# Masked attention and convolution on eight cores: two query tiles to a context, units taken pair by pair

## The chip, the cores and the metric

The kernel runs on the eight cores of one Trainium2 chip. Each core computes one of the eight batch entries; nothing is exchanged between cores. The time is that of the slowest core, in microseconds on the device.

## The reference, cut

Per core `x` is 512 channels by 1024 places, and the row `cond` of 1024 zeros and ones is at once the mask of the attention and the input that supplies the taps of the convolution.

```python
q      = xt @ Wq.T                       # xt: places x channels; 8 heads of 64
scores = einsum('bhqd,bhkd->bhqk', qh, qh) / 8
logits = (scores * cmask + (1 - cmask) * NEG) * rmask
attn   = softmax(logits)
ctx    = einsum('bhqk,bhkd->bhqd', attn, qh)     # queries, keys and values are the same q
x      = x + transpose(ctx @ Wo.T)
x      = x + conv(x, cond)               # along the channels, causal, 8 taps per place
```

Queries that are masked out get the mean of all values, so only the unmasked places (about half, here never more than 576) need real attention.

## The kernel before

The unmasked places are gathered to the front, and the short program handles 576 of them: five tiles of 128 places, the fifth half full. The other tiles (5, 6, 7) need only a mean row and the convolution. Products that need more than one pass are split into a high part (rounded, on ScalarE) and a low part (the rest), and TensorE adds three products of the parts.

The work is cut into 20 **units**. A unit is one query tile and one pair of heads (128 channels); the first 16 are tiles 0 to 3, the last four, called joint, are the half tile 4, whose two heads share one matmul. `unit(n)` in the kernel before is `divmod(n, PAIRS)`: all four pairs of tile 0, then of tile 1, and so on. The class `Order` writes down by hand, for each unit, the steps of TensorE in order, with the PSUM banks they use (`claim` waits until the step that held the bank before is done with it). The names of the steps are:

- T, Q, V: transposed rows, projection (L1198, in two halves of the columns), values (L1209).
- S: the scores (L1233, L1228 for joint units). Behind them VectorE takes the row maxima (L1585), ScalarE the exponentials with their sums (L1413), one head after the other. S of unit n + 1 waits for the exponentials of unit n, since both use the same banks, and for X.
- X: transposes of the fifth key tile's probabilities (`turn_fifth`, L1174), copied by ScalarE (`copy_fifth`, L1424) in the middle of the next unit's exponentials.
- PA, PV: transposes of the other four key tiles, one per head (L1174), copied by ScalarE (L1420).
- O: the context, probabilities times values (`context`, L1286), two units later.
- R: the reciprocals of the sums spread over the rows (`spread`, L1263), copied by VectorE (L1594). VectorE then multiplies O in place (`normalise`, L1604), ScalarE makes the high part (L1434), VectorE the low part (`low_of_context`, L1611). Only then is O's bank free, and R uses the same bank.
- W: context times Wo (L1299), three matmuls of 512 columns to a pair, `OUTPUT_AT` gives the units. VectorE adds W to the rows (`add_attended`, L1617).
- C: convolution of a tile on TensorE (`convolve_part`, L1318), high parts of the rows first, low parts second. Tiles 0, 2 and half of tile 4 (`TENSOR_TILES`). VectorE convolves tiles 5, 6, 1, 3 and the other half of tile 4, one tap a step (L1638 for the first tap, L1641 for the others); `CONV_BY` says how many steps are to be done by each unit. Tile 7 is done by GpSimd (L1752) with products from ScalarE (L1475).
- MEAN, MB, F: the mean row (L1328, L1336) and the last search for indices (L285).

Every engine runs its instructions strictly in the order written. GpSimd gathers rows (L272), makes the low part of Wo (L1732), adds mean rows and products (`extra`, L1752, in the order of `EXTRAS`), and at the end writes the tiles out (L1716).

Of the kernel before, what the change touches and what calls it, by code (L numbers as in the profile page):

```python
# [38 lines left out]
TENSOR_TILES, POOL_TILES = (0, 2, 4), (7,)  # L39
MEANS_AT, WO_AT, TAPS_AT, ATTENDED_AT = (0, 1), (3, 4), 5, {0: 7, 2: 15}  # L40
OUTPUT_AT = (5, 5, 6, 6), (10, 10, 11, 11), (13, 13, 14, 14), (17, 17, 17, 17)
ADD_AT = 7, 12, 15, 18
TAP_ORDER = (PAD,) + tuple(range(PAD))
CONV_STEPS = [(j, tap) for tap in TAP_ORDER for j in (5, 6)] + [(j, tap) for j in (1, 3, 4) for tap in TAP_ORDER]
CONV_BY = 6 * ((0, 0),) + ((1, 2), (2, 4), (5, 6), (7, 9), (11, 12), (14, 16), (16, 17), (18, 19), (20, 21), (21, 22),
                           (22, 23), (24, 24), (26, 27), (28, 30))
CONV_TAIL = 31, 32
EXTRAS = [(j, None) for j in (0, 5, 6, 1, 7, 2)] + [(7, tap) for tap in range(PAD)] + [(3, None), (4, None)]
SPREAD_AT = 5, 10, 14
MADE = [(j, tap) for j, tap in EXTRAS if j < NT or tap is not None]  # L50
# [408 lines left out]
def path_memory(nc, plan):  # L459
    r = Memory()  # L460
    nq = plan.nq
    with ExitStack() as ctx:
# [16 lines left out]
        r.neg_row = sb("neg_row", [P, 2, TT], F32R)  # L479
    return r  # L480
# [558 lines left out]
def unit(n):  # L1039

    return divmod(n, PAIRS)


def joint(n):

    return n >= (NT - 1) * PAIRS

# [6 lines left out]
def from_column(j):  # L1054

    return D // 2 if j == NT - 1 else 0


class Order:


    def __init__(self):
# [3 lines left out]
                        (("Q", 0, 0), (N_BANK,)), (("Q", 0, 1), (4,)), (("Q", 1, 0), (5,))]  # L1066
        beside = {0: [(("Q", 1, 1), (O_BANK,)), (("V", 0, 0), (N_BANK,)), (("V", 0, 1), (4,))],
                  1: [(("Q", 2, 0), (N_BANK,)), (("Q", 2, 1), (O_BANK,)), (("V", 1, 0), (N_BANK,)),
                      (("V", 1, 1), (4,))],
                  2: [(("Q", 3, 0), (N_BANK,)), (("Q", 3, 1), (4,)), (("V", 2, 0), (N_BANK,)), (("V", 2, 1), (5,)),  # L1070
                      (("MEAN",), (N_BANK,))],
                  3: [(("V", 3, 0), (4,)), (("V", 3, 1), (5,)), (("F",), (4,))],
                  4: [(("MB",), (N_BANK,))],
                  8: [(("C", 0, 0), (N_BANK,))], 9: [(("C", 0, 1), None)],
                  16: [(("C", 2, 0), (N_BANK,)), (("C", 2, 1), None)]}
        for t, units in enumerate(OUTPUT_AT):
            for p, n in enumerate(units):
                beside[n] = beside.get(n, []) + [(("W", t, p), (N_BANK,) if p == 0 else None)]
# [45 lines left out]
def short_memory(nc, m):  # L1124
    r = Memory()
    with ExitStack() as ctx:
# [7 lines left out]
        r.turned, r.fifth = sb("turned", [P, 2, (NT - 1) * P]), sb("fifth", [P, 2, 2, P])  # L1134
        r.ctx_hi, r.ctx_lo = sb("ctx_hi", [P, 2, PAIRS, P], F32R), sb("ctx_lo", [P, 2, PAIRS, P], F32R)
# [23 lines left out]
def short_tensor(nc, pe, m, r, order):  # L1159
# [108 lines left out]
    def context(n):  # L1268
        t, p = unit(n)
        s = claim(("O", n))  # L1270
        if t == 0:
            taken(("V", p, 1))
# [266 lines left out]
def short_vector(nc, dve, m, r, order):  # L1539
# [125 lines left out]
    for n in range(UNITS):  # L1665
# [31 lines left out]
        if n:  # L1697
            copy_spread(n - 1)
# [200 lines left out]
```

## Time and profile before

| | us |
|---|---|
| median of 3 runs | 175.32 (174.4 to 175.38) |
| profiled execution | 173.84 |
| span of its slowest core (core 0) | 172.1 |
| spans of all cores | 168.6 to 172.1 |

The profiled execution lasts 1.74 us longer than the span of its slowest core, from the first to the last instruction. Busy shares are over the span; lines are those of the kernel before unless said otherwise.

### The profile page before, as it was taken

Reading aid. Unit: us, or ns where it says so; the run is one execution under the profiler, and the core shown is the slowest. Engines: PE = TensorE matmul, PEld = TensorE weight load, DVE = VectorE, ACT = ScalarE, POOL = GpSimd, SP = SyncE. Lnnn points to the kernel's source line nnn. Section 1 sums busy time; section 2 is a strip of 40 time slices with the busy share of each in tenths; the row PEclk is TensorE's granted clock in tenths of the full one; section 3 lists DMA queues with packets and bytes.
Section 4 is the critical chain, followed back from the end, with each engine's and each line's share of the span. In section 5 each row is a group of like instructions: output and inputs, shape, how many; then the busy total and the mean of one; then the engine's idle time right before and its main releaser. Section 6 shows DMA issues by size and latency. Waiting matters only on the chain.

```text
span 172.1 us, 3294 instructions; the slowest of 8 cores (168.6 to 172.1 us)
## 1 busy us (share of the span) xinstructions
PE 144.0 (84%) x1214; PEld 109.9 (64%) x1214; DVE 101.0 (59%) x287; ACT 91.3 (53%) x228; POOL 42.0 (24%) x47
## 2 busy tenths in 40 slices
PE   0895999999996989987999999899989994788510
PEld 0463998879465768755777776677767774476410
DVE  6985444381143455698957878677653537743560
ACT  3144229896137257976939677886794512420100
POOL 6271000000002815690221122212246030002010
PEclk9999699999998589999999999999999996557995
DMA  2665899400000510000000000000004130001001
GB/s 59 190 179 127 219 257 321 184 4 2 0 0 4 143 43 4 0 0 4 2 0 4 0 0 4 0 0 6 2 0 184 64 122 2 0 0 65 0 13 65
DMA packets 3575, 9.76 MB, mean 57 GB/s; under 512 B 480, under 2 KB 480, under 8 KB 3552
## 3 DMA queue, kind: packets, MB, share of 16 engines
q1 hardware_dynamic: 2272, 5.25, 10.6%
q0 software_dynamic: 1280, 4.23, 7.9%
q8 instruction: 12, 0.20, 0.4%
q14 instruction: 11, 0.09, 0.2%
HBM read 7.38 MB, written 2.10 MB: 55 GB/s over the span
## 4 chain that ended last, share of the span: by engine, by line
PE 59%; DVE 18%; ACT 12%; issue 4%; DMA 3%; POOL 1%; POOLq 0%; DVEq 0%
PE bank L1286 12%; PE pair L1174 10%; PE bank L1299 8%; PE pair L1233 7%; ACT prob_short L1413 6%; DVE weights_then_rows L1641 5%; PE bank L1318 4%; PE bank L1263 3%; PE pair L1198 3%; DMA xg<-x_rows,token_at 3%; DVE pair L1585 3%; PE bank L1198 3%; PE pair L1228 2%; PE bank L1328 2%; DVE choice L297 2%
## 5 line engine op out<-in xcount | busy, mean ns | idle before, releaser
L1413 ACT ACTIVATE prob_short<-pair,neg_max_short 128x576 f32<-128x576 f32 x36 | 26.5, 736 | 35.7 <-DVE neg_max_short L1585 35.6
L1585 DVE CUSTOM_DVE_ANT_0 pair<-pair,mask_row_short 128x576 f32<-128x576 f32 x36 | 26.7, 780 | 16.5 <-PE pair L1233 13.1
L1174 PE MATMUL pair<-ident,prob_short 128*128 128x128 f32 (+1 forms) x180 | 29.4, 294 | 0.0
L1641 DVE SCALAR_TENSOR_TENSOR weights_then_rows<-xg,weights_then_rows 128x512 f32<-128x512 f32 (+1 forms) x35 | 23.8, 693 | 0.4
L1286 PE MATMUL bank<-turned_short,v_short 128*64 128x128 f32 (+1 forms) x304 | 21.3, 288 | 2.8 <-DVE spread_short L1594 2.8
L1174 PEld LDWEIGHTS pair<-ident,prob_short 128*128 128x128 f32 (+1 forms) x180 | 19.3, 142 | 6.4 <-issue 6.0
L1286 PEld LDWEIGHTS bank<-turned_short,v_short 128*64 128x64 f32 x304 | 16.8, 150 | 6.4 <-DVE spread_short L1594 3.6
L1420 ACT ACTIVATE turned_short<-pair 128x512 f32<-128x512 f32 x36 | 19.5, 592 | 1.2 <-PE pair L1174 1.2
L272 POOL DMA_INDIRECT xg<-x_rows,token_at x8 | 8.1, 1012 | 46.7 <-DVE token_at L305 45.2
L1233 PE MATMUL pair<-q_parts_short 64*128 64x288 f32 x192 | 17.7, 319 | 0.4 <-DVE q_parts_short L1560 0.4
L1752 POOL TENSOR_TENSOR weights_then_rows<-weights_then_rows,x_by_channel 128x512 f32<-128x512 f32 x7 | 9.0, 1279 | 30.8 <-ACT x_by_channel L1475 30.8
L1233 PEld LDWEIGHTS pair<-q_parts_short 64*128 64x128 f32 x192 | 13.9, 193 | 3.8 <-issue 3.1
L1716 POOL DMA_INDIRECT out<-weights_then_rows,token_at x8 | 7.8, 969 | 32.4 <-DVE weights_then_rows L1641 31.4
L1594 DVE COPY spread_short<-bank 128x128 f32<-128x128 f32 x19 | 5.4, 283 | 12.5 <-PE bank L1263 10.1
L1299 PE MATMUL bank<-wo_hi,ctx_hi_short 128*128 128x512 f32 x20 | 9.4, 472 | 1.2 <-DVE ctx_lo_short L1611 1.2
L1263 PE MATMUL bank<-ident,recip_short 128*64 128x128 f32 x64 | 7.3, 307 | 2.7 <-DVE ctx_lo_short L1611 2.7
L1424 ACT ACTIVATE fifth_short<-pair 64x256 f32<-64x256 f32 (+1 forms) x20 | 6.9, 346 | 3.6 <-PE pair L1174 3.6
L1752 POOL TENSOR_TENSOR xg<-xg,x_by_channel 128x512 f32<-128x512 f32 x5 | 6.0, 1198 | 11.1 <-ACT x_by_channel L1475 11.1
L1286 PE MATMUL bank<-fifth_short,v_short 64*64 64x128 f32 (+1 forms) x76 | 8.5, 304 | 0.0
L1299 PE MATMUL bank<-wo_hi,ctx_lo_short 128*128 128x512 f32 x20 | 8.4, 421 | 0.0
L1299 PE MATMUL bank<-wo_lo,ctx_hi_short 128*128 128x512 f32 x20 | 8.4, 418 | 0.0
L1263 PEld LDWEIGHTS bank<-ident,recip_short 128*64 128x64 f32 x64 | 3.3, 138 | 7.8 <-DVE ctx_lo_short L1611 4.2
(137 smaller groups left out, 243.8 us busy)
## 6 DMA issues: line engine op xcount, KB each, us to landing
x_by_channel<-x SPq DMA_DIRECT2D x2, 1024.0 KB, 9.0
weights_then_rows<-wqT SPq DMA_DIRECT2D x1, 1024.0 KB
weights_then_rows<-woT SPq DMA_DIRECT2D x1, 1024.0 KB, 13.4
wo_by_row<-wo SPq DMA_DIRECT2D x1, 1024.0 KB, 15.6
xg<-x_rows,token_at POOLq DMA_INDIRECT x8, 4.2
out<-weights_then_rows,token_at POOLq DMA_INDIRECT x8
mask<-maskT SPq DMA_DIRECT2D x1, 4.0 KB, 2.0
```

The lines of the kernel that those rows point to most:

```text
L272: nc.gpsimd.indirect_dma_start(m.xg[:, j, PAD:ROW], None, m.x_rows, bass.IndirectOffsetOnAxis(ap=m.token_at[:, j:j + 1], axis=0)).then_inc ...
L1174: return nc.tensor.matmul(out, rows, m.ident[:], start=True, stop=True, is_transpose=True)
L1198: last = nc.tensor.matmul(q[:, 0:HALF], w[:, c, p * P:(p + 1) * P], xt[:, c, cols], start=n == 0 and c == 0, stop=n == 2 and c == DC - 1)
L1233: last = nc.tensor.matmul(m.pairs[hh][:, a, 0:HALF], r.q_parts[rows, p, own, t * P:(t + 1) * P], r.q_parts[rows, p, other, keys], **flags)
L1263: last = nc.tensor.matmul(s[hh * DK:(hh + 1) * DK, P:2 * P], r.recip[:, n % 2, hh:hh + 1].to_broadcast([P, DK]), m.ident[:], start=True, s ...
L1286: last = nc.tensor.matmul(out, r.v[rows, p, i * P + hh * DK:i * P + (hh + 1) * DK], probs, start=i == 0, stop=i == NT - 1)
L1299: last = nc.tensor.matmul(w, ct[:, j % 2, p, :], wo[:, p, :], start=p == 0 and n == 0, stop=p == PAIRS - 1 and n == 2)
L1413: nc.scalar.activation(r.prob[:, n % 2, hh, :].rearrange("p (a k) -> p a k", a=2), s[:, :, 0:HALF], ACT.Exp, bias=r.neg_max[:, n % 2, hh:h ...
L1420: taken(nc.scalar.activation(r.turned[:, 1 if key[0] == "PV" else 0, :], made(key), ACT.Copy), key)
L1585: nc.vector.tensor_tensor_reduce(s, s, r.mask_row[:].rearrange("p (a k) -> p a k", a=2), -SCALE, BIG, ALU.add, ALU.min, r.neg_max[:, n % 2 ...
L1641: ins = nc.vector.scalar_tensor_tensor(y, m.xg[:, j, tap:tap + cols], m.xg[:, j, PAD + D + tap:PAD + D + tap + 1], y, ALU.mult, ALU.add)
L1752: ins = nc.gpsimd.tensor_tensor(to, to, more, ALU.add)
```

## The change

- **Order of units.** Units 0 to 7 are now tiles 0 and 1 in turn, pair by pair, units 8 to 15 tiles 2 and 3. The projections Q and the values V, needed two units apart now, spread over units 0 to 5 (they took units 0 to 3).
- **Two tiles to a context.** Units 2g and 2g + 1 form group g. O, R, the copy of R, normalise, the high and the low part are done once for a group, 256 columns wide (R: twice as many matmuls at once). `normalise` writes to a buffer in SBUF, two deep, and O's bank is free as soon as it has. The copies of transposed probabilities get a second buffer.
- **GpSimd makes the low part of the context** (8 instructions of 128x256) for groups 0 to 7, and the low part of tile 4's rows. Its extras follow behind these, by `EXTRAS_BY`.
- **Tile 0's convolution** leaves TensorE (and its copies ScalarE and VectorE) and becomes eight steps on VectorE. Tile 4 is split at column 192 and not 256: TensorE takes 320 columns.
- **W** of tiles 0 and 1 moves to units 6 to 12, of tile 2 to 13 to 18, of tile 3 to 17 and 18; tile 2's convolution goes to unit 19 and the tail.
- `copy_fifth` stays on ScalarE, with a wait on X.

```diff
-TENSOR_TILES, POOL_TILES = (0, 2, 4), (7,)
+TENSOR_TILES, POOL_TILES = (2, 4), (7,)
+LAST_GROUPS = (NT - 1) * PAIRS // 2
+CONTEXTS = LAST_GROUPS + PAIRS
+FIRST_COLUMN = 192
-OUTPUT_AT = (5, 5, 6, 6), (10, 10, 11, 11), (13, 13, 14, 14), (17, 17, 17, 17)
-ADD_AT = 7, 12, 15, 18
+OUTPUT_AT = (7, (6, 8, 9, 10)), (7, (11, 11, 12, 12)), (7, (13, 15, 17, 18)), (5, (17, 17, 17, 18))
+ADD_AT = 11, 13
...
+CONV_BY = 7 * ((0, 0),) + ((0, 2), (2, 5), (5, 9), (9, 12), (14, 16), (17, 20), (20, 24), (24, 26), (28, 30), (31, 32),
+                           (32, 32), (32, 33), (33, 36))
+CONV_TAIL = 38, 40
+EXTRAS = [(j, None) for j in (5, 6, 7, 0, 1, 2, 3, 4)] + [(7, tap) for tap in range(PAD)]
+EXTRAS_BY = 0, 0, 2, 8, 10, 12, 15, 15
...
+MADE_BY = 7 * (0,) + (2, 3, 5, 6, 7, 8, 9, 10, 11, 12) + 3 * (12,)
...
 def unit(n):
 
-    return divmod(n, PAIRS)
+    if joint(n):
+        return NT - 1, n - (NT - 1) * PAIRS
+    return 2 * (n // (2 * PAIRS)) + n % 2, n % (2 * PAIRS) // 2
...
+def units_of(u):
+
+    return [2 * u, 2 * u + 1] if u < LAST_GROUPS else [(NT - 1) * PAIRS + u - LAST_GROUPS]
...
-            if n > 1:
-                row += [(("O", n - 2), (O_BANK,))]
+            if n > 1 and ends_group(n - 2):
+                row += [(("O", group_of(n - 2)), (O_BANK,))]
...
-                    probs, out = turned[rows, hh, :], s[heads, 0:P]
+                    out, probs = s[heads, 0:2 * P], (r.turned[rows, :, hh, i * P:(i + 1) * P]
+                                                     if i < NT - 1 else r.fifth[rows, u % 2, :, hh, :])
...
-            last = nc.vector.tensor_tensor(o[:, 0:P], o[:, 0:P], r.spread[:], ALU.mult)
+            last = nc.vector.tensor_tensor(to, o[:, 0:2 * P].rearrange("p (t q) -> p t q", t=2),
+                                           r.spread[:].rearrange("p (t q) -> p t q", t=2), ALU.mult)
...
+    def low_of_context(u):
+        t, p = unit(units_of(u)[0])
+        if u == 0:
+            pool.wait_ge(m.made["Q"], order.done(("Q", PAIRS - 1, 1)))
+        pool.wait_ge(m.ctx_high, u + 1)
+        nc.gpsimd.tensor_tensor(r.ctx_lo[:, t:t + 2, p, :], r.context[:, u % 2, :, :],
+                                f32(r.ctx_hi[:, t:t + 2, p, :]), ALU.subtract).then_inc(m.ctx_low, 1)
...
-    pool.wait_ge(m.taken["F"], 1)
-    gather(nc, pool, m, len(GROUPS) - 1)
-    for c in range(DC):
-        low_of_wo_chunk(c)
-    for n in range(len(EXTRAS)):
-        extra(n)
-    for j in STORES:
+    for u in range(LAST_GROUPS):
+        low_of_context(u)
+        if u == 0:
+            pool.wait_ge(m.taken["F"], 1)
+            gather(nc, pool, m, len(GROUPS) - 1)
+            for c in range(DC):
+                low_of_wo_chunk(c)
+        if u:
+            for n in range(EXTRAS_BY[u - 1], EXTRAS_BY[u]):
+                extra(n)
+        for j in STORED_BEHIND.get(u, ()):
+            store(j)
+    for j in STORES[:-1]:
         store(j)
+    low_of_attended(NT - 1)
+    store(STORES[-1])
...
-        m.taken["S"], m.taken["O"] = m.exps, m.ctx_low
+        m.taken["S"], m.taken["O"] = m.exps, m.normalised
```

On TensorE, unit 9 of the kernel before stands so: R, X, the scores, a context of 128 columns, PA and PV, and a part of tile 0's convolution.

```order
L1263 MATMUL bank<-ident,recip_short 64x128 x2
L1174 MATMUL pair<-ident,prob_short 64x128 x2
L1233 MATMUL pair<-q_parts_short 128x288 x12
L1286 MATMUL bank<-turned_short,v_short 64x128 x8
L1286 MATMUL bank<-fifth_short,v_short 64x128 x2
L1174 MATMUL pair<-ident,prob_short 128x128 x8
L1318 MATMUL bank<-rows_lo_late,tap_diag_short 128x512 x8
```

In the changed kernel, from PA and PV in unit 10 to those in unit 11 (one line number has become another: L1203 for L1174, L1262 for L1233, L1320 for L1286, L1336 for L1299, L1295 for L1263; `wq_lo` holds the low part of the context):

```order
L1203 MATMUL pair<-ident,prob_short 128x128 x8
L1336 MATMUL bank<-wo_hi,ctx_hi_short 128x512
L1336 MATMUL bank<-wo_hi,wq_lo 128x512
L1336 MATMUL bank<-wo_lo,ctx_hi_short 128x512
L1295 MATMUL bank<-ident,recip_short 64x128 x4
L1203 MATMUL pair<-ident,prob_short 64x128 x2
L1262 MATMUL pair<-q_parts_short 128x288 x12
L1320 MATMUL bank<-turned_short,v_short 64x256 x8
L1320 MATMUL bank<-fifth_short,v_short 64x256 x2
L1203 MATMUL pair<-ident,prob_short 128x128 x8
```

An even unit has lost its context, an odd one has one twice as wide, and the convolution is gone from here.

On GpSimd, the stretch between the low parts of Wo and the first product of tile 7 stands so in the kernel before:

```order
L1732 TENSOR_TENSOR wo_lo<-weights_then_rows,wo_hi 128x512 [waits wo_high] x4
L1752 TENSOR_TENSOR xg<-xg,x_by_channel 128x512 [waits extra_made,taken_MB]
L1752 TENSOR_TENSOR xg<-xg,mean_row 128x512 x2
L1752 TENSOR_TENSOR xg<-xg,x_by_channel 128x512 [waits extra_made]
L1752 TENSOR_TENSOR xg<-xg,mean_row 128x512
L1752 TENSOR_TENSOR xg<-xg,x_by_channel 128x512 [waits extra_made]
```

And so in the changed one (L1788 is the low part of a context, L1821 an extra):

```order
L1801 TENSOR_TENSOR wo_lo<-weights_then_rows,wo_hi 128x512 [waits wo_high] x4
L1788 TENSOR_TENSOR wq_lo<-context_short,ctx_hi_short 128x2x128 [waits ctx_high] x2
L1821 TENSOR_TENSOR xg<-xg,mean_row 128x512 [waits taken_MB]
L1821 TENSOR_TENSOR xg<-xg,mean_row 128x512
L1788 TENSOR_TENSOR wq_lo<-context_short,ctx_hi_short 128x2x128 [waits ctx_high]
L1821 TENSOR_TENSOR xg<-xg,mean_row 128x512
L1821 TENSOR_TENSOR xg<-xg,x_by_channel 128x512 [waits extra_made] x5
L1788 TENSOR_TENSOR wq_lo<-context_short,ctx_hi_short 128x2x128 [waits ctx_high]
```

The extras now stand behind the low parts of groups 2 and 3, which are made in units 7 and 9.

On TensorE, the end of the kernel before, from the last context on (L1318 is the convolution of tile 4's half):

```order
L1286 MATMUL pair<-turned_short,v_short 64x64 x8
L1286 MATMUL pair<-fifth_short,v_short 64x64 x2
L1299 MATMUL bank<-wo_hi,ctx_hi_short 128x512
L1299 MATMUL bank<-wo_hi,ctx_lo_short 128x512
L1299 MATMUL bank<-wo_lo,ctx_hi_short 128x512
L1318 MATMUL pair<-rows_hi_late,tap_diag_late 128x256 x8
L1318 MATMUL pair<-rows_lo_late,tap_diag_late 128x256 x8
```

And the end of the changed one, from the last context on (L1358 is the convolution, the first of tile 2):

```order
L1320 MATMUL pair<-turned_short,v_short 64x64 x8
L1320 MATMUL pair<-fifth_short,v_short 64x64 x2
L1358 MATMUL pair<-rows_lo_late,tap_diag_short 128x512 x8
L1336 MATMUL bank<-wo_hi,ctx_hi_short 128x512
L1336 MATMUL bank<-wo_hi,wq_lo 128x512
L1336 MATMUL bank<-wo_lo,ctx_hi_short 128x512
L1336 MATMUL bank<-wo_hi,ctx_hi_short 128x512
L1336 MATMUL bank<-wo_hi,wq_lo 128x512
L1336 MATMUL bank<-wo_lo,ctx_hi_short 128x512
L1358 MATMUL pair<-rows_hi_late,tap_diag_late 128x320 x8
L1358 MATMUL pair<-rows_lo_late,tap_diag_late 128x320 x8
```

Half of tile 2's convolution now stands between the last context and the last two pairs of W. In the kernel before TensorE goes from the last context straight to the last pair of W.

## Rows read from the trace of the kernel before

**Rows 1.** The page: busy time by engine, and the granted clock of 40 slices.

```profile
PE 144.0 (84%) x1214; PEld 109.9 (64%) x1214; DVE 101.0 (59%) x287; ACT 91.3 (53%) x228; POOL 42.0 (24%) x47
...
PEclk9999699999998589999999999999999996557995
```

**Rows 2.** VectorE's rows in time: maxima of unit 6, maxima of unit 16.

```profile
71.30 0.77 DVE L1585 CUSTOM_DVE_ANT_0 pair<-pair,mask_row_short 128x576 f32<-128x576 f32 x1 [1.03 <-PE pair L1233]
...
127.26 0.77 DVE L1585 CUSTOM_DVE_ANT_0 pair<-pair,mask_row_short 128x576 f32<-128x576 f32 x1 [0.75 <-PE pair L1228]
```

**Rows 3.** The chain that ended last: unit 9 with a convolution, unit 10 with W.

```profile
88.32 0.99 PE pair L1233 x12
89.31 1.39 PE bank L1286 x20
90.70 1.02 PE pair L1174 x8
91.72 1.88 PE bank L1318 x8
93.60 0.37 PE bank L1263 x4
93.97 0.34 PE pair L1174 x2
...
97.71 1.41 PE bank L1299 x6
...
140.54 0.90 PE bank L1286 x20
```

**Rows 4.** The same chain in unit 12, which has neither W nor convolution.

```profile
105.33 1.00 PE pair L1233 x10
106.36 0.77 DVE pair L1585
...
108.32 0.71 ACT prob_short L1413 x2
...
109.23 0.30 DVE ctx_lo_short L1611
109.58 0.44 PE bank L1263 x4
```

**Rows 5.** Groups by line and shape: VectorE's taps of 512 columns.

```profile
L1641 DVE SCALAR_TENSOR_TENSOR weights_then_rows<-xg,weights_then_rows 128x512 f32<-128x512 f32 x28 | 20.4, 744 | 0.1
```

**Rows 6.** In time, unit 7: VectorE, and GpSimd's extras beside it.

```profile
72.97 1.12 DVE L1638 TENSOR_SCALAR weights_then_rows<-xg,last_tap 128x512 f32<-128x512 f32 x1
74.16 0.29 DVE L1611 TENSOR_TENSOR ctx_lo_short<-bank,ctx_hi_short 128x128 fp32r<-128x128 f32 x1
74.37 1.99 DVE L1568 CAST last_queries_short<-q_parts_short 64x128 fp32r<-64x128 f32 x2
...
73.76 1.28 POOL L1752 TENSOR_TENSOR xg<-xg,x_by_channel 128x512 f32<-128x512 f32 x1
```

**Rows 7.** VectorE in time: the same two kinds of instruction without GpSimd beside them.

```profile
81.03 0.46 DVE L1568 CAST last_queries_short<-q_parts_short 64x128 fp32r<-64x128 f32 x2
...
109.44 0.48 DVE L1638 TENSOR_SCALAR weights_then_rows<-xg,last_tap 128x512 f32<-128x512 f32 x1
```

**Rows 8.** TensorE in stretches: us, busy (instructions), granted clock, DMA; core 0, then core 7.

```profile
22.00:72.00 50.00, 46.69 (x406) 0.93 0.27 80
140.00:158.00 18.00, 13.89 (x107) 0.62 0.07 25
...
22.00:72.00 50.00, 45.40 (x418) 1.00 0.26 78
```

**Rows 9.** Joint units and tail, in time: TensorE, VectorE, GpSimd.

```profile
144.30 0.48 PE L1174 MATMUL bank<-ident,recip_short 128*128 128x128 f32 x1 [2.29 <-DVE ctx_lo_short L1611]
...
160.79 0.75 DVE L1617 SCALAR_TENSOR_TENSOR xg<-bank,valid,xg 128x512 f32<-128x512 f32 x1 [1.05 <-PE bank L1299]
...
167.24 0.96 POOL L1716 DMA_INDIRECT out<-weights_then_rows,token_at  x1 [10.17 <-DVE weights_then_rows L1641]
```

More of the change, by code:

```diff
@@ L1253, in turn_fifth, with spread, context @@
         return last
[L1255 to L1268 removed]
+    def spread(u):
+        s = claim(("R", u))
+        pe.wait_ge(m.inverted, u + 1)
+        for n in units_of(u):
+            i, tile = spot(n)
+            cols = slice((2 + tile) * P, (3 + tile) * P)
+            if joint(n):
+                last = turn(s[:, cols], r.recip[:, i, tile, 0:1].to_broadcast([P, P]))
+            else:
+                for hh in range(2):
+                    last = nc.tensor.matmul(s[hh * DK:(hh + 1) * DK, cols],
+                                            r.recip[:, i, tile, hh:hh + 1].to_broadcast([P, DK]), m.ident[:],
+                                            start=True, stop=True)
+        made(last, ("R", u))
+    def context(u):
+        n = units_of(u)[-1]
         t, p = unit(n)
[L1270 to L1271 removed]
+        s = claim(("O", u))
+        if t == 1:
             taken(("V", p, 1))
@@ L1586, in maxima, with invert @@
                                        ALU.min, r.neg_max[:, n % 2, hh:hh + 1]).then_inc(m.maxima_taken, 1)
-    def invert(n):
-        heads = slice(0, 1 if joint(n) else 2)
+    def invert(u):
+        n = units_of(u)[-1]
         dve.wait_ge(m.exps, exps_to(n))
-        nc.vector.reciprocal(r.recip[:, n % 2, heads], r.sums[:, n % 2, heads]).then_inc(m.inverted, 1)
-    def copy_spread(n):
-        taken(nc.vector.tensor_copy(r.spread[:], made(("R", n))[:, P:2 * P]), ("R", n))
-    def normalise(n):
-        dve.wait_ge(m.taken["R"], order.done(("R", n)))
-        o = made(("O", n))
-        if joint(n):
+        sums, recip = ((x[:, u % 2, 0, 0:1] if joint(n) else x[:, u % 2, :, :]) for x in (r.sums, r.recip))
+        nc.vector.reciprocal(recip, sums).then_inc(m.inverted, 1)
@@ new lines, in copy_spread, with normalise @@
+    def copy_spread(u):
+        cols = slice(0, P if joint(units_of(u)[0]) else 2 * P)
+        taken(nc.vector.tensor_copy(r.spread[:, cols], made(("R", u))[:, 2 * P:2 * P + cols.stop]), ("R", u))
+    def normalise(u):
+        dve.wait_ge(m.taken["R"], order.done(("R", u)))
+        if u > 1:
+            dve.wait_ge(m.ctx_high, u - 1)
+            if u - 2 < LAST_GROUPS:
+                dve.wait_ge(m.ctx_low, u - 1)
+            else:
+                dve.wait_ge(m.last_ctx_low, u - 1 - LAST_GROUPS)
+        o, to = made(("O", u)), r.context[:, u % 2, :, :]
+        if joint(units_of(u)[0]):
@@ L1605, in normalise @@
         last.then_inc(m.normalised, 1)
[L1607 to L1612 removed]
+    def low_of_context(u):
+        p = unit(units_of(u)[0])[1]
+        dve.wait_ge(m.ctx_high, u + 1)
+        nc.vector.tensor_tensor(r.ctx_lo[:, 0, p, 0:DK], r.context[:, u % 2, 0, 0:DK],
+                                f32(r.ctx_hi[:, 0, p, 0:DK]), ALU.subtract).then_inc(m.last_ctx_low, 1)
```

229 lines of the change are left out of this document (118 added, 111 removed).

## The prediction, made before the changed kernel ran

> **What bounds the kernel now.** I read the page first, then the chain that ended last, then each stage in time. TensorE is busy 84% of the span and the other engines 24 to 59% [rows 1]. The chain goes through TensorE wherever it has something extra: unit 9 is X 0.34, scores 0.99, context 1.39, PA and PV 1.02, half a convolution 1.88, R 0.37, together 5.99 us, one row starting where the last one ends; with two pairs of W (1.41) in place of the convolution a unit takes 5.5 [rows 3]. Without either TensorE has 4.1 us of work, and there a loop through the other engines is the bound. In unit 12 it runs from the scores over the first maxima (1.03 later), the exponentials (the second ends at 109.03) and on to the low part of the context, 109.53, behind which R waits, because it uses O's bank; with R 0.44 and X 0.34 the unit takes 5.0 [rows 4]. The span falls into three parts: 71.3 us to the maxima of unit 6, 56.0 for units 6 to 15, and 44.8 for the joint units and the tail [rows 2]. The last part is the loosest: TensorE runs at a granted clock of 0.62 between 140 and 158 us [rows 8], R of a joint unit waits 2.29 us for a low part that stands on VectorE behind an addition and two taps, and from the last addition of W, at 160.79, it is 11.3 us to the end [rows 9].
>
> **The change part by part.**
>
> Wide contexts. The twenty instructions of a context take 1.39 us at 128 columns and 0.90 at 64 [rows 3], so 64 columns cost 0.49, and 256 should take 2.37. Two narrow ones take 2.78; 0.41 saved, eight times, is 3.3 us of TensorE's work. If width alone counted, it would be 0; I take the straight line, since it goes through two rows. The price is that odd units now hold all of it: X, scores, context, PA and PV are 4.7, and even units 2.4 plus R 0.74.
>
> Tile 0's convolution. TensorE loses twice 1.88, 3.8 us; the 64 further columns of tile 4 give back sixteen times 1.88/8 x 64/512, 0.5. VectorE gets eight taps at 0.74 [rows 5], 5.9 us, and loses sixteen low parts of 0.30 [rows 4], 4.8, to GpSimd, where half of a 512-column instruction of 1.28 [rows 6], 0.64, stands in for each of eight. VectorE's sum hardly moves, but 30 of its taps now have to be done by unit 15.
>
> R and the bank. O's bank is free after normalise, so the loop of rows 4 ends with the second exponentials: 105.33 to 109.03 and X 0.34, 4.1 us in place of 5.0 for a unit without extra work.
>
> Units 6 to 15, one by one. An even unit costs the loop, 4.1, unless VectorE has more to do: 1.5 maxima, 0.35 for the wide copy of R, its taps. An odd unit is VectorE's: normalise waits for the wide context, 0.1 + 2.4 after the scores, and takes 0.35, and taps, additions and casts stand behind it; two to four taps make 5.6 to 6.9. Two units have a stall that the order shows. In unit 7 VectorE's first taps need extras 1 and 2, which GpSimd now makes behind the low part of group 2: context 2.5, normalise 0.4, high part 0.4, low part 0.64, two extras 2.56, then the tap, 7.1 in all, where 4.7 would do. In unit 9 ScalarE's fourth and fifth products wait, by their ring of three buffers, for the fourth and fifth extra, behind the low part of group 3: ScalarE is free for unit 10's exponentials 9.4 us after the scores of unit 9, where 7 would do, so unit 10 takes 6.4. The ten are then 4.1, 7.1, 4.3, 6.0, 6.4, 6.9, 5.0, 5.6, 4.2, 5.7, together 55.3, against 56.0. What TensorE saves is eaten: it is no longer the bound here.
>
> Beside GpSimd. A first tap took 1.12 and two casts 1.99 while extras ran on GpSimd, against 0.48 and 0.46 alone [rows 6, 7]; a subtraction that reads PSUM took 0.29 there, as elsewhere. Casts in units 10 and 11 and the taps of unit 7 will stand beside extras: four such meetings, 0.6 to 0.8 each, of which a part falls into the stall of ScalarE. I add 1.0.
>
> Units 0 to 5. The same projections, values, MEAN, F and MB are done. The scores of unit 0 start 0.4 earlier, since half a projection moves behind them; but Q and V share banks 4 and 5 with PA and PV, and in units 1, 2 and 4 TensorE then waits for ScalarE's copies, which stand behind the exponentials. With the old durations I come out at 71.2, so this part stays 71.3, with two pairs of W (1.4, counted above) still to do.
>
> Joint units and tail. W of tile 3 and half of W of tile 2 come in at units 17 and 18, 4.2 us of matmuls, and tile 2's convolution, 3.8, now fills the waits of unit 19 and the tail. Low parts of the joint contexts stand ahead of the additions on VectorE. TensorE's own work, step by step at full clock: unit 16 2.8 us, unit 17 6.4, unit 18 3.9, unit 19 4.9 (0.5 of it a wait for normalise), the tail to the last W 7.9 (0.5 a wait for the last reciprocal): 25.9. Behind it, the addition 0.75, the high part 0.45, sixteen matmuls of 320 columns 2.4, a copy 0.45 and some 6.3 from there to the end: from the last step before the write at 167.24 the kernel before needs 5 to 6 as well [rows 9]. That is 36.3 in all, against 44.8: 8.5 saved, the largest term.
>
> The clock. Core 0 had granted clock 0.93 between 22 and 72 us, core 7 had 1.00, and their busy times there are 46.69 and 45.40 [rows 8]: some 7 us at 1.2 GHz cost 1.3. TensorE's clock stood at 0.5 after the idle 2.29 us ahead of 144.30. The changed kernel has idle stretches of 2 us or more in units 2, 4 and 10 by the steps above; I add 2.7 for two further falls on the slowest core.
>
> Sum: 71.3 + 55.3 + 1.0 + 36.3 + 2.7 = 166.6 us of span; with 1.74 around it 168.3; the median of the runs stood 1.48 above the profiled execution, so 169.8 for the median.
>
> **The Trainium skill against this.** The extras of rows 6 show VectorE held up in two kinds of instruction; no row shows a tap of rows 5, which reads two tiles in SBUF, beside an arithmetic instruction of GpSimd. The Trainium skill, page "SBUF — State Buffer", section "Who interferes with whom", says that a VectorE instruction with two SBUF inputs also contends with a GpSimd instruction that reads SBUF, and that one blocks for the whole of the other. The two kinds of rows 6 agree with it; for the taps no run here shows it, and what it would do is the second rival.
>
> **The rivals.**
>
> First, better: the extras meet nobody on VectorE and the clock holds. The 1.0 and the 2.7 go, the two stalls stay; span 162.9, time 166.1. For it: four meetings are short, and core 7 kept its clock between 22 and 72 us [rows 8]. Against it: GpSimd's order leaves these extras no other place.
>
> Second, slower: taps wait for GpSimd. In units 9, 11, 13 and 15 GpSimd's low part and two or more extras start just when VectorE begins its four taps. If the two take turns, as the casts did (one instruction of GpSimd to each, 1.99 for two), each of these units grows by a low part and two extras, 0.64 + 2 x 1.28 = 3.2, less about 0.5 of slack, four times, 10.8; it also drags the products behind the extras by about 1. What the clock costs no longer counts, since TensorE idles anyway: 166.6 + 10.8 + 1 - 2.7 = 175.7, time 178.9. Two such units take the whole gain of 5.5, so it decides from there on. For it: VectorE has no slack in these units. Against it: VectorE's queue may keep its turn while several taps follow one another.
>
> Third, no change: the joint units gain less. If TensorE falls to the lower clock in the tail as before (0.62 over 18 us), 13.7 of them are at half clock, which by the 1.3 for 7 us above cost 2.5 more; and if TensorE's waits for ScalarE's copies in units 1, 2 and 4 cost units 0 to 5 another 2 to 3, the span is 166.6 + 2.5 + 2.5 = 171.6 and the time 174.8.
>
> That the change doesn't save TensorE's work at all (contexts at 2.78) would cost 3.3 of work but little time, since odd units are VectorE's: 171, inside the forecast's range.
>
> **How the numbers follow.** Forecast 169.8, its own range 166.5 to 173: 0.47. First rival, 166: 0.10. Second, 178.9: 0.26. Third, 174.8: 0.17. A measurement of this kernel tells about 1% from no change, 173.6 to 177.1. Faster: the forecast and the first rival, 0.57. Same: the third, 0.17. Slower: the second, 0.26. The range takes all but 2 in 10: half of the first rival is left out below 165, and a part of the second above 179, which gives 165 to 179.
>
> **What would show it.** Right: contexts of 256 columns near 2.4 us; the maxima of unit 6 near 71 and of unit 16 near 127; VectorE waiting in unit 7 for an extra and ScalarE in unit 9; W of tile 4 done some 26 us after unit 16. Wrong: taps of 512 columns with a mean well above 0.74 (the second rival), unit 6 past 74, or a granted clock near 0.6 in the tail (the third).

## The result, and the profile after

The changed kernel takes 195.41 us (193.18 to 196.59, 4 runs) against 175.35 of the kernel before in the same runs: a ratio of 1.108 (95% interval 1.095 to 1.122). Two of the four runs, 196.02 and 196.59, had the cores of one die at a lower clock, and the ratio leaves such runs out. Forecast were 169.8, at most 179. The profiled execution took 194.79; its slowest core is core 4, with a span of 192.8, and the rows of this section are that core's unless another is named. All eight cores lie between 186.5 and 192.8.

VectorE's maxima of unit 6 and of unit 16, which answer to [rows 2], cut the span as the prediction cut it.

```profile
76.34 0.77 DVE L1629 CUSTOM_DVE_ANT_0 pair<-pair,mask_row_short 128x576 f32<-128x576 f32 x1 [3.21 <-PE pair L1262]
...
150.84 0.73 DVE L1629 CUSTOM_DVE_ANT_0 pair<-pair,mask_row_short 128x576 f32<-128x576 f32 x1
```

| us of span | before | forecast | after |
|---|---|---|---|
| to the maxima of unit 6 | 71.3 | 71.3 | 76.3 |
| units 6 to 15 | 56.0 | 56.3 (55.3 and 1.0 beside GpSimd) | 74.5 |
| joint units and tail | 44.8 | 36.3 | 42.0 |
| two further falls of the clock | | 2.7 | (in the parts) |
| span | 172.1 | 166.6 | 192.8 |

The middle holds most of the miss, and it is not spread over it. From maxima to maxima, units 6 to 15 take 4.07, 7.33, 4.90, **10.59**, 6.53, **11.49**, 4.78, **9.78**, 4.91 and **10.12**; forecast were 4.1, 7.1, 4.3, 6.0, 6.4, 6.9, 5.0, 5.6, 4.2 and 5.7. Six of ten are within 0.75. Units 9, 11, 13 and 15 take 42.0 where 24.2 were forecast, 17.8 more: the four odd units in which four taps stand behind normalise.

The page shows nothing of this at a glance: TensorE's share has gone from 84% [rows 1] to 77%, and no engine took over.

```profile
PE 148.3 (77%) x1038; PEld 106.0 (55%) x1038; DVE 108.7 (56%) x253; ACT 89.1 (46%) x210; POOL 52.4 (27%) x56
...
PEclk9995799985999879998599669879859759999996
```

Compare the last row with the one in [rows 1]: seven tenths or less stand in twelve of the 40 places now, in seven before.

The chain that ended last, from the exponentials of unit 8 to the maxima of unit 12, is to be read beside [rows 3, 4]:

```profile
89.67 0.73 ACT prob_short L1454 x2
...
90.86 1.74 PE pair L1262 x12
92.60 4.57 PE bank L1320 x20
...
97.30 0.44 DVE context_short L1656
...
98.25 1.24 POOL wq_lo L1788
99.49 4.69 POOL xg L1821 x3
...
107.98 1.74 PE pair L1262 x11
109.71 4.55 PE bank L1320 x20
...
114.73 0.74 DVE xg L1669
115.47 2.86 DVE weights_then_rows L1693 x2
118.33 1.22 DVE last_queries_short L1612
```

Two things are to be seen. The scores take 1.74 and the context 4.57, where 1.0 and 2.4 were reckoned: TensorE runs at 1.2 GHz there (granted clock 0.54, below). And behind normalise (L1656) the chain goes in unit 9 through GpSimd's additions, for whose places in the ring ScalarE's products wait, and in unit 11 through taps and a cast that take two to five times what they took alone [rows 5, 7].

The second is clearest in unit 13. The chain again, from the addition of W on; the four taps (L1693) follow each other on VectorE without a gap:

```profile
129.76 0.74 DVE xg L1669
130.50 1.17 DVE weights_then_rows L1693
...
131.69 1.67 DVE weights_then_rows L1693
...
133.39 1.65 DVE weights_then_rows L1693
...
135.06 0.75 DVE weights_then_rows L1693
```

and GpSimd's rows in time beside them, the low part of a context and two additions of products:

```profile
130.37 0.74 POOL L1788 TENSOR_TENSOR wq_lo<-context_short,ctx_hi_short 128x256 fp32r<-128x256 f32 x1 [10.91 <-ACT ctx_hi_short L1475]
131.07 3.40 POOL L1821 TENSOR_TENSOR weights_then_rows<-weights_then_rows,x_by_channel 128x512 f32<-128x512 f32 x2
```

The first tap starts with the low part and takes 1.17, the next two start with an addition each and take 1.67 and 1.65, the last, behind the last addition, 0.75. The additions take 1.70 each, against 1.28 in [rows 6]. The two engines go turn by turn while both have work. Over all 35 taps of 512 columns the mean is 993 ns, against 744 [rows 5]:

```profile
L1693 DVE SCALAR_TENSOR_TENSOR weights_then_rows<-xg,weights_then_rows 128x512 f32<-128x512 f32 x35 | 34.0, 993 | 0.6
```

What reads PSUM is left alone. In unit 10 GpSimd makes five additions from 101.13 to 107.65; VectorE's rows in time show maxima and the copy of R, which read PSUM, beside them at their usual length, and only the two casts between them, SBUF to SBUF, stretched (0.46 alone, [rows 7]).

```profile
103.23 0.73 DVE L1629 CUSTOM_DVE_ANT_0 pair<-pair,mask_row_short 128x576 f32<-128x576 f32 x1
...
104.60 2.10 DVE L1612 CAST last_queries_short<-q_parts_short 64x128 fp32r<-64x128 f32 x2
106.73 0.42 DVE L1640 COPY spread_short<-bank 128x256 f32<-128x256 f32 x1
```

TensorE in stretches (columns as in [rows 8]): the contexts of units 9, 11 and 15 at 0.54 to 0.59, and the joint units at full clock.

```profile
92.00:97.30 5.30, 5.30 (x28) 0.54 0.02 3
109.50:115.00 5.50, 5.50 (x30) 0.59 0.00 0
140.00:145.50 5.50, 5.50 (x30) 0.57 0.01 3
160.00:180.00 20.00, 18.90 (x156) 1.00 0.11 40
```

What TensorE did before the first of these stretches: it waited 1.11 us for the reciprocals, which stand on VectorE behind unit 7's first taps and so behind their wait for an extra, then 1.10 and 0.42 for ScalarE. The scores of unit 9 are the first work at the low clock, before any tap of unit 9 has been stretched.

```profile
87.97 0.66 PE L1295 MATMUL bank<-ident,recip_short 128*64 128x128 f32 x8 [1.11 <-DVE recip_short L1636]
89.72 0.30 PE L1203 MATMUL pair<-ident,prob_short 128*64 128x128 f32 x1 [1.10 <-ACT fifth_short L1468]
90.44 0.42 PE L1203 MATMUL pair<-ident,prob_short 128*64 128x128 f32 x1 [0.42 <-ACT prob_short L1454]
90.79 1.81 PE L1262 MATMUL pair<-q_parts_short 64*128 64x288 f32 x12
```

And TensorE in time in unit 2, where the forecast saw no change: the values wait for ScalarE's copies, and the scores behind them take 1.81.

```profile
41.88 1.19 PE L1238 MATMUL pair<-ident_r,q_parts_short 128*128 128x128 f32 x6 [2.57 <-ACT turned_short L1461]
...
45.47 1.81 PE L1262 MATMUL pair<-q_parts_short 64*128 64x288 f32 x12
```

### The profile page after: what moved, and what is told of

The parts are those of the page before. It is cut to its first block, busy times and chain, and to the rows that moved or that the text cites. A ratio compares the mean times of both kernels' runs of the same rounds, so it can differ in the third digit from the quotient of the medians.

```text
span 192.8 us, 2874 instructions; the slowest of 8 cores (186.5 to 192.8 us)
## 1 busy us (share of the span) xinstructions
PE 148.3 (77%) x1038; PEld 106.0 (55%) x1038; DVE 108.7 (56%) x253; ACT 89.1 (46%) x210; POOL 52.4 (27%) x56
## 4 chain that ended last, share of the span: by engine, by line
PE 47%; DVE 23%; ACT 13%; POOL 6%; issue 5%; DMA 3%; DVEq 0%; POOLq 0%
PE bank L1320 16%; DVE weights_then_rows L1693 10%; PE pair L1262 8%; ACT prob_short L1454 7%; PE pair L1227 5%; POOL xg L1821 3%; DMA xg<-x_rows,token_at 3%; DVE pair L1629 2%; PE pair L1203 2%; PE bank L1227 2%; DVE choice L302 2%; PE bank L1336 2%; PE pair L1238 2%; PE bank L1368 2%; DVE xg L1669 2%
## 5 line engine op out<-in xcount | busy, mean ns | idle before, releaser
L1693 DVE SCALAR_TENSOR_TENSOR weights_then_rows<-xg,weights_then_rows 128x512 f32<-128x512 f32 (+1 forms) x42 | 37.8, 918 | 0.8
L1203 PE MATMUL pair<-ident,prob_short 128*128 128x128 f32 (+1 forms) x180 | 28.8, 285 | 8.7 <-ACT fifth_short L1468 6.0
L1788 POOL TENSOR_TENSOR wq_lo<-context_short,ctx_hi_short 128x256 fp32r<-128x256 f32 x8 | 6.4, 805 | 94.4 <-ACT ctx_hi_short L1475 52.0
L1203 PEld LDWEIGHTS pair<-ident,prob_short 128*128 128x128 f32 (+1 forms) x180 | 19.4, 135 | 18.3 <-issue 7.0
L1320 PE MATMUL bank<-turned_short,v_short 128*64 128x256 f32 (+1 forms) x176 | 27.1, 469 | 0.0
L1262 PE MATMUL pair<-q_parts_short 64*128 64x288 f32 x192 | 21.5, 368 | 1.1 <-DVE q_parts_short L1604 1.1
L1320 PEld LDWEIGHTS bank<-turned_short,v_short 128*64 128x64 f32 x176 | 14.1, 183 | 10.1 <-issue 9.3
L1262 PEld LDWEIGHTS pair<-q_parts_short 64*128 64x128 f32 x192 | 17.0, 236 | 4.4 <-issue 2.6
L1656 DVE TENSOR_TENSOR context_short<-bank,spread_short 128x256 f32<-128x256 f32 x8 | 3.4, 425 | 19.4 <-PE bank L1320 19.4
L1821 POOL TENSOR_TENSOR weights_then_rows<-weights_then_rows,x_by_channel 128x512 f32<-128x512 f32 x7 | 11.3, 1608 | 4.4 <-ACT x_by_channel L1522 4.2
L1295 PE MATMUL bank<-ident,recip_short 128*64 128x128 f32 x64 | 5.8, 303 | 8.1 <-DVE recip_short L1636 8.1
L1475 ACT ACTIVATE ctx_hi_short<-context_short 128x256 fp32r<-128x256 f32 x8 | 3.3, 418 | 14.1 <-DVE context_short L1656 14.1
L1295 PEld LDWEIGHTS bank<-ident,recip_short 128*64 128x64 f32 x64 | 3.8, 146 | 10.3 <-issue 10.1
L1336 PE MATMUL bank<-wo_hi,ctx_hi_short 128*128 128x512 f32 x16 | 7.3, 453 | 0.5 <-DVE xg L1669 0.5
L1320 PE MATMUL bank<-fifth_short,v_short 64*64 64x256 f32 (+1 forms) x44 | 7.2, 408 | 0.0
```

Of the source, the lines that this page charges most:

```text
L1203: return nc.tensor.matmul(out, rows, m.ident[:], start=True, stop=True, is_transpose=True)
L1262: last = nc.tensor.matmul(m.pairs[hh][:, a, 0:HALF], r.q_parts[rows, p, own, t * P:(t + 1) * P], r.q_parts[rows, p, other, keys], **flags)
L1295: last = nc.tensor.matmul(s[hh * DK:(hh + 1) * DK, cols], r.recip[:, i, tile, hh:hh + 1].to_broadcast([P, DK]), m.ident[:], start=True, st ...
L1320: last = nc.tensor.matmul(out, r.v[rows, p, i * P + hh * DK:i * P + (hh + 1) * DK], probs, start=i == 0, stop=i == NT - 1)
L1336: last = nc.tensor.matmul(w, ct[:, j % (NT - 1), p, :], wo[:, p, :], start=p == 0 and n == 0, stop=p == PAIRS - 1 and n == 2)
L1693: ins = nc.vector.scalar_tensor_tensor(y, m.xg[:, j, tap:tap + cols], m.xg[:, j, PAD + D + tap:PAD + D + tap + 1], y, ALU.mult, ALU.add)
```

## The experiments

The theory after the result (**contention**): taps and casts of VectorE and additions of GpSimd take turns, the odd units stretch, TensorE idles behind them, its clock falls, and the next wide context takes twice its time. Rivals: the **clock** falls for its own reasons and the stretched taps only fill the time; the **place** of the extras in GpSimd's queue (the two stalls of the prediction) is all; or taps are long for another reason than GpSimd. Every kernel is the changed one with the edit shown (diffs are cut), the last three with the edits of those before as well, where the text says so.

**Extras of 8 columns.** The additions leave out the other 504 columns, so the mean row and tile 7's products are mostly missing from what is computed.

```diff
-        ins = nc.gpsimd.tensor_tensor(to, to, more, ALU.add)
+        ins = nc.gpsimd.tensor_tensor(to[:, 0:8], to[:, 0:8], more[:, 0:8], ALU.add)
```

> Each of the fifteen additions of GpSimd (the extras) takes 8 columns in place of 512, so the mean row and tile 7's products are for the most part left out; order, waits and all other work stay. Contention theory: the taps, 918 ns in the mean, go back to about 745, the casts to 0.23 each; units 9, 11, 13 and 15 lose 2.5 to 3.5 us each, the waits for extras in units 7 and 9 go as well (2.4 and 2.5), span 175 to 178. Clock theory (the half clock over the wide contexts is the cause, the stretched taps only its cover): taps get shorter but the odd units keep 8 us or more, span above 184.

It takes 175.32 us, 1.002 of the kernel before (0.993 to 1.012): the whole loss is gone with the width of these fifteen instructions. Units 6 to 15 take 56.8 (core 0), against the 56.3 forecast, but that the sums agree is in part luck: units 7 and 10, whose stalls shrink too, take 1.8 and 1.2 less than forecast, units 11 and 15 take 1.5 and 1.7 more. Groups by line and shape:

```profile
L1693 DVE SCALAR_TENSOR_TENSOR weights_then_rows<-xg,weights_then_rows 128x512 f32<-128x512 f32 x35 | 27.2, 798 | 0.6
L1821 POOL TENSOR_TENSOR weights_then_rows<-weights_then_rows,x_by_channel 128x8 f32<-128x8 f32 x7 | 3.7, 532 | 5.0 <-ACT x_by_channel L1522 5.0
L1612 DVE CAST last_queries_short<-q_parts_short 64x128 fp32r<-64x128 f32 x8 | 1.7, 218 | 0.1
```

The taps are back to 798 (the low parts still meet some), the casts to 218. The additions of 8 columns show the other side: 532 ns in the mean, though they take 201 where no tap runs. They wait for the tap. Contention, or the place of the extras, since short extras also free the queue; not the clock by itself. But the clock still falls in places: the contexts of units 11 and 15 take 3.59 and 3.49 here (core 0), against 2.45 at full clock. Here is TensorE's stretch in unit 11:

```profile
100.00:105.00 5.00, 5.00 (x33) 0.66 0.00 0
```

**Taps ahead of normalise.** This leaves GpSimd's queue as it is.

```diff
+AHEAD = {9: 9, 11: 16, 13: 24, 15: 30}
...
         if n > 1 and ends_group(n - 2):
+            conv_to(AHEAD.get(n, 0))
             normalise(group_of(n - 2))
```

> In units 9, 11, 13 and 15 the four taps stand ahead of normalise on VectorE, in the 2 to 3 us in which it waits for the wide context and GpSimd has nothing, in place of behind it. Contention theory: these taps take 0.74 and each of the four units loses 3 to 4 us, span 177 to 181; taps of even units may meet the extras that are left. Rival, that taps are long for another reason (ScalarE, the matmuls beside them): they stay near 1.2 us wherever they stand, and the span stays above 187.

182.49 us (two runs, 181.99 and 182.99), span 180.1. Units 9, 11, 13 and 15 take 5.90, 8.31, 8.56 and 5.20 on core 0, where the changed kernel's core 0 has 9.00, 10.69, 10.92 and 9.09. Unit 9's four taps take 2.74 together, 5.08 in the changed kernel. VectorE in time, core 0, from the second maxima to normalise:

```profile
91.73 0.80 DVE L1630 CUSTOM_DVE_ANT_0 pair<-pair,mask_row_short 128x576 f32<-128x576 f32 x1
...
92.44 2.74 DVE L1694 SCALAR_TENSOR_TENSOR weights_then_rows<-xg,weights_then_rows 128x512 f32<-128x512 f32 x4
95.09 0.42 DVE L1657 TENSOR_TENSOR context_short<-bank,spread_short 128x256 f32<-128x256 f32 x1
```

The same taps, not beside GpSimd, have their old time. They stand beside other matmuls than before (the wide context), but with extras of 8 columns they kept their place and were short too, so no other cause is needed. Unit 10 takes 8.77 (6.54): its casts and taps now meet the extras.

**TensorE kept busy.**

```diff
         s = claim(("R", u))
+        if 3 <= u < LAST_GROUPS:
+            for _ in range(8):
+                nc.tensor.matmul(s[:, 0:D], m.ident_r[:], r.q_parts[:, 0, 1, 0:D], start=True, stop=True)
```

> Ahead of R of groups 3 to 7 TensorE makes eight matmuls of 512 columns whose result R overwrites, some 1.9 us of useless work in the wait for the reciprocals. Clock theory: the granted clock stays at the upper level, scores of odd units go from 1.74 to 1.06 and contexts from 4.5 to 2.6, so units 9, 11, 13 and 15 lose 1.5 to 2.7 each, span 184 to 187. Contention theory: taps stay near 0.92 and the odd units above 7.5, whatever the clock does. If the clock still falls in the 1.5 us behind R, nothing changes: 191 to 194.

188.65 us (187.8 and 189.5), ratio 1.072 (1.049 to 1.094): by the two ratios some 6.4 us less than the changed kernel, with more work; units 6 to 15 of core 4 take 68.4 in place of 74.5. Unit 9 on core 1, first TensorE's stretch, then its context and VectorE's taps in time:

```profile
92.00:97.30 5.30, 5.30 (x47) 1.00 0.02 3
```

```profile
92.28 1.95 PE L1323 MATMUL bank<-turned_short,v_short 128*64 128x256 f32 x16
95.79 5.08 DVE L1696 SCALAR_TENSOR_TENSOR weights_then_rows<-xg,weights_then_rows 128x512 f32<-128x512 f32 x4
```

The clock is 1.00 where it was 0.54, the context takes half, and the four taps 5.08, to the hundredth what they took at the low clock. So the two costs can be told apart, and what this kernel holds of the clock is worth about 6 of the 19 us that the ratio of 1.108 stands for. It didn't hold it everywhere: the clock still fell in unit 11 on core 1, behind an idle stretch of 2.58.

**Extras earlier.**

```diff
-EXTRAS_BY = 0, 0, 2, 8, 10, 12, 15, 15
+EXTRAS_BY = 0, 3, 5, 8, 10, 12, 15, 15
```

The edit also lets GpSimd wait for the gathered rows before the first extra, for which the changed kernel has no wait.

> GpSimd makes the three extras of tiles 5 to 7 behind the low part of group 1, two more behind that of group 2, and the last three of the mean row behind group 3, in place of 0, 2 and 6. If the two stalls that the order shows (first taps of unit 7 behind two extras, exponentials of unit 10 behind ScalarE's products) are what they were priced at, unit 7 falls from 7.3 to 4.9 and unit 9 (9.0 to 10.6) by about 2, span 188 of 192.8; units 11 to 15 don't move. If only contention counted, nothing is gained: the same number of taps meets extras.

183.08 us (180.92 and 185.25), some 12 less than the changed kernel, with spans of 176.4 to 183.4 where 188 was expected. On core 4 unit 7 takes 4.68 (7.33), unit 9 6.61 (10.59) and unit 10 4.98 (6.53), units 11, 13 and 15 10.01, 8.66 and 10.22 (11.49, 9.78, 10.12). The two stalls of the prediction were there: unit 7's was worth 2.65 (priced 2.4), unit 10's 1.55 (priced 2.3). Unit 9 gains 4.0 where about 2 was expected: TensorE no longer idles behind unit 7's wait, and the context of unit 9 runs at full clock. The taps, meanwhile, are nearly as long as before, 962 ns in the mean (993), and unit 9's four still take 4.28.

```profile
86.78 1.95 PE L1320 MATMUL bank<-turned_short,v_short 128*64 128x256 f32 x16
```

```profile
L1693 DVE SCALAR_TENSOR_TENSOR weights_then_rows<-xg,weights_then_rows 128x512 f32<-128x512 f32 x35 | 32.9, 962 | 0.6
```

So the place of the extras isn't all, but it is a second cause and not a small one. Taps moved alone and extras moved alone each take back 12 to 13 us; both together, with the casts moved as well (below), take back 16 to 18. The shares overlap and can't be added.

**The front.** VectorE's search for indices behind the maxima of unit 2.

```diff
-        if n == 1:
+        if n == 2:
             choose(nc, dve, m, len(GROUPS) - 1)
```

> One edit of the changed kernel: VectorE's search for indices (eight instructions, 1.81 us) moves from ahead of the maxima of unit 2, where those maxima wait 1.5 us for it, to behind them. Theory of the front: this wait makes TensorE idle 2.57 us ahead of the values in unit 2, the clock falls, and the scores and the first context behind it run at half speed; then the idle is 1.1, the granted clock between 40 and 50 us goes from 0.66 to above 0.9, and units 2 to 6 lose 2.5 to 3.5 us. Rival: the clock falls all the same; then they lose 1.5 at most, or nothing, where TensorE's own work is the bound.

192.37 us (191.84 and 192.91), ratio 1.102 (1.093 to 1.111): not to be told from the changed kernel's 1.108. From the maxima of unit 0 to those of unit 6 the eight cores take 48.1 to 50.8 us, where they took 50.0 to 51.0: three cores gain some 2.6, one gains nothing. On core 1 unit 1 takes 6.61 (8.82), but units 2 to 5 take 38.6 (36.7), so part is given back. TensorE's idle stretch there is 1.41 us (1.76 on core 1 of the changed kernel, 2.57 on core 4), and the scores behind it still run at the low clock:

```profile
39.66 0.89 PE L1238 MATMUL pair<-ident_r,q_parts_short 128*128 128x128 f32 x6 [1.41 <-ACT turned_short L1461]
...
42.92 1.65 PE L1262 MATMUL pair<-q_parts_short 64*128 64x288 f32 x12
```

The theory of the front is only half borne out: the wait was real, but the clock still fell, for a shorter time. Between 40 and 50 us the granted clock is 0.83 on five cores, 1.00 on two and 0.66 on one, where the changed kernel has 0.66 on seven.

**The middle in another order.** Addition, casts, taps, then normalise in odd units, and the extras early (with the edit of `EXTRAS_BY` shown above).

```diff
+AHEAD = {7: 2, 9: 9, 11: 16, 13: 24, 15: 30}
+CASTS_AT = {9: 0, 11: 1, 13: 2, 15: 3}
...
-        if n > 1 and ends_group(n - 2):
-            normalise(group_of(n - 2))
         if n in ADD_AT:
             add_attended(ADD_AT.index(n))
+        if n in CASTS_AT:
+            last_queries(CASTS_AT[n])
+        conv_to(AHEAD.get(n, 0))
+        if n > 1 and ends_group(n - 2):
+            normalise(group_of(n - 2))
...
-        if 2 * PAIRS <= n < 3 * PAIRS:
-            last_queries(n - 2 * PAIRS)
```

> VectorE's program of odd units in the order maxima, addition, casts, four taps, normalise, so that every instruction that met GpSimd stands where GpSimd has nothing to do; and the extras of the mean row earlier, as in the earlier run. Contention theory: taps 0.75 to 0.80 in the mean, units 6 to 16 take 56 to 60 us in place of 72 to 74, span 172 to 176, the same as with extras of 8 columns. Rival: normalise, now 2 us later, holds up the low part, R and W, and what is won in taps is lost there: span 178 or more, as with the taps alone moved.

177.59 us, slowest span 175.7. Units 6 to 15 take 54.7 on four cores and 58.0 on the other four, with nothing left out, and the taps 786 in the mean. Normalise 2 us later costs less than the meetings did.

**Both.** The edits of the last two kernels in one.

> Both of the other two edits in one kernel. If front and middle are separate causes, their gains add up: 2 to 3 us below the middle alone, span 169 to 173, time 171 to 175, level with the kernel before or 1 to 2% below it. If the middle takes the front's gain (its wait for extras counts from the mean row, not from unit 6), it stays where the middle alone is.

174.36 us, ratio 0.996 (0.992 to 1.000): level with the kernel before, and 3.2 below the middle alone, so the gains add up as the first theory had it. The spans of its cores lie between 166.0 (mean granted clock 0.960) and 174.3 (0.900); core 6, at 166.0, shows what is next. ScalarE in unit 13, then TensorE:

```profile
115.24 0.42 ACT L1477 ACTIVATE ctx_hi_short<-context_short 128x256 fp32r<-128x256 f32 x1 [3.36 <-DVE context_short L1658]
115.56 1.07 ACT L1463 ACTIVATE turned_short<-pair 128x512 f32<-128x512 f32 x2
...
116.20 1.14 PE L1205 MATMUL pair<-ident,prob_short 128*128 128x128 f32 x8 [2.62 <-ACT turned_short L1463]
```

ScalarE waits 3.36 for normalise, now late, with the copies that TensorE needs queued behind that wait.

**High part behind the copies.** On top of both, in ScalarE's program:

```diff
-        if n > 1 and ends_group(n - 2):
+        if n > 1 and joint(n - 2):
             high_of_context(group_of(n - 2))
         for key in order.units[n]:
             work(key)
+        if n > 1 and ends_group(n - 2) and not joint(n - 2):
+            high_of_context(group_of(n - 2))
```

> The kernel with front and middle mended, and one more move: in odd units ScalarE copies the transposed probabilities of the unit before ahead of the context's high part, not behind it. In the run before, ScalarE waited 2.3 to 3.4 us for normalise with those copies behind it, and TensorE for the copies (1.18, 0.57 and 2.62 us in units 10, 12 and 14). Theory: these waits are what is left of the loop; units 10, 12 and 14 lose 1 us or more each, the clock holds, and the span is 163 to 166 on an undisturbed die (166.0 was the best core before), time 169 to 171. Rival: a pair of units holds 10.7 us of VectorE's work, and odd units are bound by it already (6.0); then nothing is gained, 173 to 175.

171.24 us (170.01 to 172.0, 4 runs), ratio 0.975 (0.961 to 0.989): faster than the kernel before, by 1 to 4%. In unit 9 the copies go first and the wait falls behind them:

```profile
88.71 1.07 ACT L1463 ACTIVATE turned_short<-pair 128x512 f32<-128x512 f32 x2
91.14 0.42 ACT L1477 ACTIVATE ctx_hi_short<-context_short 128x256 fp32r<-128x256 f32 x1 [1.37 <-DVE context_short L1660]
```

TensorE's waits for these copies in units 10, 12 and 14 are gone (core 1), but the units lose only 0.2, 0.3 and 0.9 against core 6 of the run before, not 1 or more. The larger gain is that all eight cores now take 54.1 to 55.0 for units 6 to 15, where they took 54.7 to 58.0.

**Two taps moved to unit 17**, on top of the last (the entries of `CONV_BY` for units 15 to 17).

```diff
-(28, 30), (31, 32), (32, 32)
+(28, 30), (30, 30), (30, 32)
```

> The same, and the two taps of unit 16, which took 1.15 and 1.75 beside GpSimd's last additions, moved to unit 17, where VectorE waits 3.4 us. By the contention theory unit 16 loses 1 to 1.5 us, since its next maxima wait for those taps; unit 17 gets nothing. If unit 16 is bound by R and the copies, nothing changes.

173.26 us (170.62 to 176.41). Unit 16 takes 3.11 in place of 3.54, 0.4 less and not 1 or more, and unit 17 gives the 0.4 back at 7.28. Nothing is won.

## Why the prediction was wrong, step by step

**Beside GpSimd** is the step that failed: "I add 1.0", for four meetings of casts and first taps. Cutting the fifteen additions to 8 columns takes the ratio from 1.108 to 1.002. On core 4 the taps and casts of units 9, 11, 13 and 15 take 2.1, 2.3, 2.3 and 2.2 more than alone (5.08 against 4 x 0.744 in unit 9, and so on), 8.9 of their 17.8. The contexts there, at the low clock, take 4.57, 4.55, 3.30 and 4.43 where 2.45 is theirs at full clock (unit 9 of the kernel with TensorE kept busy, from 92.28 to its next step), 7.1 more. Some 1.8 of the 17.8 weren't assigned.

**The second rival** had the mechanism, the four units and the point; it got 0.26 and a time of 178.9. Its price of 10.8 compares with 8.9 for the turns themselves and 17.8 in all, and the error is in the sentence that the clock "no longer counts, since TensorE idles anyway". The opposite holds: because TensorE idles, its clock falls, and what it does at the low clock are the scores and the context on which normalise and the next taps wait. The stretched taps and casts aren't alone in this: ahead of unit 9 it was the wait for an extra in unit 7, and with additions of 8 columns units 11 and 15 still lost some of the clock. The reason against the rival, that VectorE's queue may keep its turn while taps follow one another, is refuted by the rows of unit 13: each of GpSimd's three instructions there stretches one tap. The Trainium skill, page "SBUF — State Buffer", section "Who interferes with whom", was right on the taps, in direction and in what is exempt (the maxima read one input from PSUM). In size it says that one engine blocks for the whole of the other's instruction; a tap and an addition together take 1.67 to 1.70 here, less than the 2.02 of 0.74 and 1.28 in turn.

**The clock**, 2.7 for two further falls, was mis-sized with it: the four contexts alone lose 7.1, and with it held in some of the units the time fell by some 6.4. Its price of 1.3 came from busy time over 50 us of the kernel before [rows 8], not from a context on the path, which loses 2.1.

**Wide contexts, R and the bank, the two stalls** came out: 2.45 for 256 columns (2.37 forecast), 4.07 for unit 6 (4.1), 7.33 for unit 7 (7.1), 6.53 for unit 10 (6.4). What no term had is what unit 7's stall does behind it: extras made earlier gave unit 9 back 4.0 us. That context and normalise pace an odd unit was right as well.

**Units 0 to 5** were given no change, and their maxima of unit 6 came 5.0 later. Of this 0.8 lies ahead of unit 0's first maxima, which in the kernel before already stand anywhere from 22.9 to 26.5 on its eight cores; 4.2 lies in the units. TensorE waits for ScalarE's copies, as the step said, 2.57 us in unit 2, and then scores and context take 1.81 and 3.4. "With the old durations I come out at 71.2" left out that the clock falls behind such a wait. Moving the search away took 0 to 2.6 of it, by core; where the rest goes wasn't settled.

**Joint units and tail**, the largest term, gained 2.8 and not 8.5. The context of the last group runs at the low clock, 4.3 against 2.4. From the last W, done at 179.9, the end is 12.9 us away, not 10.4. GpSimd makes the low part of tile 4 only when it has issued a store (its rows in time), and one of VectorE's last taps, 0.43 alone, meets it and takes 1.29 (the chain). The chain goes through these taps to the last write, at 185.87. From there to the end it is 6.9 us, where the kernel before needed 4.9 from 167.24 [rows 9]; these 2.0 are most of the 2.5, and why they came isn't shown.

```profile
180.70 0.97 POOL L1769 DMA_INDIRECT out<-weights_then_rows,token_at  x1 [0.30 <-issue]
181.70 0.90 POOL L1796 TENSOR_TENSOR rows_lo_late<-xg,rows_hi_late 128x327 fp32r<-128x327 f32 x1
...
185.87 1.00 POOL L1769 DMA_INDIRECT out<-weights_then_rows,token_at  x1 [3.27 <-DVE weights_then_rows L1693]
```

```profile
181.54 1.29 DVE weights_then_rows L1693
```

With additions of 8 columns, with most of the contention and of the stalls gone, the kernel is only level with the kernel before (1.002), so the sum was some 6 too low even then (core 0): 4.9 up to unit 6, 0.5 in the middle and 3.4 in the tail, less the 2.7.

## What to carry to other kernels

When work moves to an engine that was idle, ask beside which instructions of the others it will stand, not only whether it has time: in the kernel before none of the taps of [rows 5] stood beside an addition of GpSimd, so its profile could not show the price, and a price that no row bounds belongs in the range at its full height, once for every instruction that can meet it. Then add what the stretched wait does to the engine behind it: where an idle stretch costs the clock, the next step on the path pays for it. Order on the queues can undo such meetings without moving work back: taps and casts placed where GpSimd waits, extras and a search moved, and copies ahead of a wait, turned +11% into -2.5%.

## What the runs showed of the hardware

A VectorE instruction with two inputs in SBUF and a GpSimd addition go turn by turn, each at the other's expense (0.74 to 1.67, 1.28 to 1.70), and even an 8-column addition waits for a whole tap (0.20 to 0.6). Casts from SBUF to SBUF are held up too (two in 0.46, beside additions 2.10), while maxima and a copy that read PSUM kept their 0.73 to 0.79 and 0.42. The granted clock of TensorE fell to the lower level behind single idle stretches of 1.4 to 2.7 us, and behind two of 1.1 with little between them; how much of the next context it took differed between cores of the same program (4.57 us on core 4, 2.96 on core 0 in unit 9). Eight useless matmuls ahead of R held it in unit 9, not in unit 11, and shortened the kernel.
